# Decoder layer on one core: GpSimd's queue reordered around the y additions, softplus sums moved to VectorE

**Profiler page.** How to read it: one execution, slowest core, us unless ns; L and a number is a source line. 1 busy time by engine, 2 the same in 40 slices (tenths; PEclk the granted TensorE clock), 3 DMA queues, 4 the chain that set the end, 5 groups by cost and what they waited for, 6 DMA issues and landing times.

```text
span 1070.6 us, 11921 instructions
## 1 busy us (share of the span) xinstructions
PE 857.0 (80%) x4144; PEld 597.3 (56%) x4144; DVE 787.6 (74%) x1015; ACT 422.8 (39%) x1129; POOL 360.6 (34%) x209
## 2 busy tenths in 40 slices
PE   1356787789966689799977579999966888998898
PEld 0143255455655457455666357556754575566776
DVE  3599997888978983798978984979869843442432
ACT  2465683356632223156632224254432232343221
POOL 3023353113334574023334574123235730101122
PEclk9778965989997699899997899999988999999799
DMA  9025951111101233321101233321012332210242
GB/s 294 0 118 192 323 212 31 60 60 50 40 1 44 74 99 103 109 90 50 40 1 45 74 99 126 96 81 47 21 45 73 99 119 94 89 41 20 69 147 64
DMA packets 43995, 91.99 MB, mean 86 GB/s; under 512 B 8032, under 2 KB 19552, under 8 KB 43328
## 3 DMA queue, kind: packets, MB, share of 16 engines
q1 hardware_dynamic: 43936, 91.23, 26.0%
HBM read 76.02 MB, written 15.20 MB: 85 GB/s over the span
## 4 chain that ended last, share of the span: by engine, by line
PE 45%; DVE 33%; issue 7%; ACT 5%; POOL 3%; DMA 2%; SPq 0%; DVEq 0%; POOLq 0%; ACTq 0%
PE bank L1325 18%; DVE h L1090 9%; PE bank L1455 8%; PE bank L1581 5%; DVE v L1079 4%; DVE v L1086 4%; DVE da L1084 4%; PE bank L1468 2%; PE bank L1493 2%; DVE h L1070 2%; DVE region L1146 2%; DMA region<-in_wo 2%; POOL y L554 2%; PE bank L1635 1%; DVE region L1173 1%
## 5 line engine op out<-in xcount | busy, mean ns | idle before, releaser
L1325 PE MATMUL bank<-x_hi,w_hl 128*128 128x512 f32 x752 | 272.9, 425 | 9.4 <-DVE region L1173 9.4
L1325 PEld LDWEIGHTS bank<-x_hi,w_hl 128*128 128x128 f32 x752 | 148.0, 197 | 51.0 <-issue 19.6
L554 POOL TENSOR_TENSOR y<-y,h 128x1024 f32<-128x1024 f32 x62 | 152.3, 2457 | 57.2 <-DVE h L1090 56.8
L567 POOL TENSOR_TENSOR region<-region 128x512 f32<-128x512 f32 x52 | 93.6, 1801 | 178.0 <-ACT region L643 178.0
L1090 DVE TENSOR_TENSOR_SCAN h<-da,v 128x1024 f32<-128x1024 f32 x64 | 150.7, 2355 | 2.2
L1325 PE MATMUL bank<-x_lo,w_hl 128*128 128x512 f32 x376 | 151.7, 403 | 0.0
L643 ACT ACTIVATE region<-bank 128x512 f32<-128x512 f32 x116 | 69.0, 596 | 199.9 <-PE bank L1455 114.1
L561 POOL TENSOR_TENSOR region<-region,sm_s 128x512 f32<-128x512 f32 x32 | 36.1, 1129 | 330.8 <-DVE sm_s L1164 330.8
L1146 DVE TENSOR_TENSOR region<-bank,rope_q 128x1024 f32<-128x1024 f32 x96 | 114.9, 1221 | 24.0 <-PE bank L1325 22.0
L1455 PE MATMUL bank<-region,n_mat 128*64 128x512 f32 x512 | 119.1, 607 | 14.6 <-DVE x L1258 9.6
L764 ACT ACTIVATE region<-bank,sm_s 128x64 f32<-128x64 f32 x256 | 76.4, 324 | 74.1 <-DVE sm_s L1158 74.1
(11 more groups left out here) (177 smaller groups left out, 1291.5 us busy)
## 6 DMA issues: line engine op xcount, KB each, us to landing
w_hl<-w_split SPq DMA_DIRECT2D x52, 512.0 KB, 3.9
w_hl<-w_split SPq DMA_DIRECT2D x32, 768.0 KB, 4.4
w<-in_w SPq DMA_DIRECT2D x52, 128.0 KB, 2.2
w_split<-w_hl SPq DMA_DIRECT2D x8, 768.0 KB, 3.3
x<-in_w SPq DMA_DIRECT2D x13, 256.0 KB, 10.2
x_raw<-in_x SPq DMA_DIRECT2D x4, 512.0 KB, 4.9
region<-in_wq SPq DMA_DIRECT2D x1, 2048.0 KB, 9.7
w_split<-x_hi SPq DMA_DIRECT2D x4, 512.0 KB, 5.6
```

Source lines behind the costliest of these rows:

```text
L554: nc.gpsimd.tensor_tensor(y[:, :, :], y[:, :, :], h[:, n % SLOTS], ALU.add).then_inc(s["y_add"], 1)
L567: nc.gpsimd.tensor_tensor(act_h[:, m, :], th_f[:, m % 2, :], gw[:, m % 2, :], ALU.mult).then_inc(s["pool_act"], 1)
L1325: last = mm(b, l, r, start=i_ == 0, stop=i_ == len(pairs) - 1)
```

**Old kernel.**

| | before |
|---|---|
| time, median of 3 (range) | 1076.84 us (1076.12 to 1077.14) |
| profiled execution: time, span | 1072.59 us, 1070.6 us |
| granted TensorE clock, mean | 0.912 |
| PE busy | 857.0 us (80%) |
| DVE busy | 787.6 us (74%) |
| ACT busy | 422.8 us (39%) |
| POOL busy | 360.6 us (34%) |
| chain that ended last | PE 45%, DVE 33%, issue 7%, ACT 5%, POOL 3% |

**Reference program.**

```python
# x: (32, 64, 256), 2048 tokens. Three residual blocks, each behind a layernorm
x = x + ssm(layernorm(x))          # conv, silu, dt = softplus(...), 16 states
x = x + attention(layernorm(x), ctx)   # 16 heads, RoPE, softmax over 64 keys
x = x + moe(layernorm(x))          # 8 experts + shared, top 2, hidden 176

# in ssm, for each of 16 states n:
dA  = exp(max(dt * A[n], log(1e-38)));  v = max(dt * xc * B[n], 1e-38)
h_t = dA_t * h_(t-1) + v_t;             y = sum_n C[n] * h  +  D * xc
```

**Change tried.** On GpSimd the y addition of a unit stands before the softmax weights (`norm`) of its pair and before the gate product (`ffn_tile`) of its tile, instead of behind them; so do the last two additions at tile 7. The five softplus operations of groups 1 to 3 leave GpSimd. On VectorE `front_c` stands in the last pair, between the score maximum and the reciprocal; `front_series` begins with one more product; the masks stand behind `x3_lo(g, 1)`; the sum is in `front_dt`, behind tile 7, and the product dt*xc is `front_out`, behind tile 8. The layernorm of group 2 moves from behind pair 0 to the head of group 0's body.

```diff
-DT_AT = 8
+C_AT = HP - 1
-FILL_FRONT = {0: "ln", 5: "conv", 6: "silu", 9: "split", 11: "third_part"}
+FILL_FRONT = {0: "ln", 5: "conv", 6: "silu", 9: "split", 11: "third_part", 13: "c"}
...
 # GpSimd
-                if n == 13:
-                    front_c(1)
-                if n == 15:
-                    front_u(1)
-            front_sum(1)
             rstd(1, 0)
-            front_out(1)
             def body(g, ahead, further):
-                if further and g:
+                if further:
                     rstd(0, g + 2)
...
                 for p in range(HP):
-                    norm(g, p)
-                    if further and g == 0 and p == 0:
-                        rstd(0, g + 2)
                     for n in states(PAIR0 + p, ahead):
                         unit(g + 1, n)
-                    if further and p == 6:
-                        front_c(g + 2)
-                if further:
-                    front_u(g + 2)
+                    norm(g, p)
                 rstd(2, g)
...
-                if further:
-                    front_sum(g + 2)
                 for m in range(MT):
                     if ahead and m == TAIL_LN:
                         rstd(1, g + 1)
-                    if further and m == DT_AT + 2:
-                        front_out(g + 2)
-                    ffn_tile(g, m)
                     for n in states(TILE0 + m, ahead):
                         unit(g + 1, n)
                     if ahead and m == TAIL_C:
                         pool.wait_ge(*s.at("unit", (g + 2) * NS * UNIT_N))
                         add_y(g + 1, NS - 2)
                         add_y(g + 1, NS - 1)
+                    ffn_tile(g, m)
...
 # VectorE
+            def front_c(g):
...
+                soft.link(V.tensor_tensor(w, e, w, ALU.subtract))
+                dve.wait_ge(*s.at("act_ln", g + 1))
+                soft.mark(V.tensor_tensor(c, c, w, ALU.add))
             def front_series(g):
...
+                soft.link(V.tensor_tensor(series, series, e, ALU.mult))
+                for k in (-1 / 2, 1.0):
+                    soft.link(V.scalar_tensor_tensor(out=series, in0=series, scalar=k, in1=e, op0=ALU.add,
+                                                     op1=ALU.mult))
+            def front_masks(g):
...
             def front_dt(g):
...
+                soft.link(V.tensor_tensor(c, c, series, ALU.add))
+                soft.link(V.scalar_tensor_tensor(out=dt, in0=dt, scalar=0.0, in1=c, op0=ALU.max, op1=ALU.add))
+
+            def front_out(g):
+                soft.mark(V.tensor_tensor(u[g % 2][:, :, :], dt_[g % 2][:, :, :], xc[g % 2][:, :, :], ALU.mult))
...
             front_series(1)
+            front_masks(1)
             tail_ln(0)
             front_dt(1)
+            front_out(1)
...
-                if further and g:
+                if further:
                     front_ln(g + 2)
...
                     if p + 1 < HP:
                         products(g, p + 1)
+                    if further and p == C_AT:
+                        front_c(g + 2)
                     softmax_inv(g, p)
-                    if further and g == 0 and p == 0:
-                        front_ln(g + 2)
...
                 x3_lo(g, 1)
+                if further:
+                    front_masks(g + 2)
                 route(g)
...
+                    if further and m == TAIL_C:
+                        front_dt(g + 2)
+                    if further and m == TAIL_C + 1:
+                        front_out(g + 2)
                     if ahead and m == TAIL_LN:
                         tail_ln(g + 1)
-                    if further and m == DT_AT:
-                        front_dt(g + 2)
```

More of the change, by code:

```diff
@@ L62 @@
 SPLITS = HP + MT
-SP_C, SP_U, SP_MASK, SP_SUM, SP_DT, SP_N = 2, 3, 7, 8, 9, 10
+SP_C, SP_MASK, SP_DT, SP_N = 2, 7, 9, 10
 SMALL = 1 / 64
@@ L333, in build @@
         block = ctx.enter_context(nc.Block())
[L335 to L362, removed]
         LN_SEM = [("ln1", "pow1"), ("ln2", "pow2"), ("ln3", "pow3")]
@@ L568, in ffn_tile @@
                                         ALU.mult).then_inc(s["pool_act"], 1)
[L570 to L581, removed]
             rstd(0, 0)
@@ L1030, in front_silu @@
                                        op0=ALU.add, op1=ALU.mult).then_inc(s["xc_ready"], 1)
+            soft = Steps(dve, s, "softplus", SP_N)
             def front_split(g):
@@ L1042, in front_third_part @@
                                 ALU.subtract).then_inc(s["bc_split"], 1)
-            def front_series(g):
-                e, c, series = sp_e[:, :, :], sp_c[:, :, :], u[g % 2][:, :, :]
[L1047 to L1055, removed]
@@ L1057, in front_dt @@
-            def front_dt(g):
[L1059 to L1062, removed]
+            def front_c(g):
+                e, c, w = sp_e[:, :, :], sp_c[:, :, :], u[g % 2][:, :, :]
+                soft.start(g)
+                if g:
+                    dve.wait_ge(*s.at("act_w", g * 2))
+                else:
+                    dve.wait_ge(*s.at("act_e", 1))
+                    V.tensor_scalar(w, e, 1.0, -1.0, ALU.add, ALU.add).then_inc(s["first_w"], 1)
+                    dve.wait_ge(*s.at("first_w", 1))
+                soft.link(V.tensor_tensor(w, e, w, ALU.subtract))
+                dve.wait_ge(*s.at("act_ln", g + 1))
+                soft.mark(V.tensor_tensor(c, c, w, ALU.add))
@@ new lines, in front_series @@
+            def front_series(g):
+                e, series = sp_e[:, :, :], u[g % 2][:, :, :]
+                dve.wait_ge(*s.at("act_q", g + 1))
+                soft.link(V.tensor_tensor(series, series, e, ALU.mult))
[3 more added lines that the diff above has]
+            def front_masks(g):
+                e, c, series = sp_e[:, :, :], sp_c[:, :, :], u[g % 2][:, :, :]
+                soft.mark(V.scalar_tensor_tensor(out=series, in0=e, scalar=SMALL, in1=series, op0=ALU.is_lt,
+                                                 op1=ALU.mult))
+                soft.mark(V.scalar_tensor_tensor(out=c, in0=e, scalar=SMALL, in1=c, op0=ALU.is_ge, op1=ALU.mult))
@@ new lines, in front_dt @@
+            def front_dt(g):
+                c, series, dt = sp_c[:, :, :], u[g % 2][:, :, :], dt_[g % 2][:, :, :]
+                dve.wait_ge(*s.at("softplus", g * SP_N + SP_MASK))
+                soft.link(V.tensor_tensor(c, c, series, ALU.add))
+                soft.link(V.scalar_tensor_tensor(out=dt, in0=dt, scalar=0.0, in1=c, op0=ALU.max, op1=ALU.add))
+            def front_out(g):
+                soft.mark(V.tensor_tensor(u[g % 2][:, :, :], dt_[g % 2][:, :, :], xc[g % 2][:, :, :], ALU.mult))
@@ L1231, in _ @@
             front_third_part(0)
-            soft_c(dve, V, 0)
-            soft_u(dve, V, 0)
+            front_c(0)
             front_series(0)
-            soft_sum(dve, V, 0)
+            front_masks(0)
             front_dt(0)
-            soft_out(dve, V, 0)
+            front_out(0)
             front = {"ln": front_ln, "conv": front_conv, "silu": front_silu, "split": front_split,
-                     "third_part": front_third_part, "series": front_series, "dt": front_dt}
+                     "third_part": front_third_part, "c": front_c}
             for n in range(NS):
```

**After the run.** Run time went down by 2.3%.

The changed kernel takes 1050.23 us, the median of four runs (1049.91 to 1050.56), against 1076.48 us before in the same session: a ratio of 0.9765, with a 95% interval of 0.9738 to 0.9793. It is faster by 25 us, give or take 3. The profiled execution of before happens to lie 4 us under that kernel's median (1072.59 us), so the two traces show 21.8 us of the difference: spans of 1070.6 and 1048.8 us.

The account below looks back on a forecast made before the run. Where the change acts, VectorE and TensorE were taken to set the end by turns. Gains of 7.5, 6.6, 8 and 4 us, less 2 us in each of two groups, gave 22 us off: 1055 us, between 1041 and 1068.

Parts of the forecast that it names:

- Pair 6: Attention pair 6: at most TensorE's 3.79 us wait for the last softmax weights comes back, in two groups: 7.5 us.
- The first gate tile: First gate tile, VectorE the limit: the maximum over v falls from 2.89 to 0.68 us, in three groups: 6.6 us gained.
- the 4 us of smaller stretches: Smaller stretches in pair 0 and before routing: 4 us gained together.
- The tail: End of the expert stage: up to 3.69 us of TensorE's wait back in three groups, 11 us, of which 8 counted.
- The middle pairs: Middle attention pairs: no gain, because TensorE sets their time.
- The cost of the softplus on VectorE: VectorE gains about 6 us of work per softplus, partly in idle time; charged at 2 us in each of two groups.
- The case against: VectorE additions and gate products, some 2.5 us later per tile, cost 6 us per softplus group: about 1085 us; slower 0.08.

**Why the prediction was right, and where its sum was not.**

Forecast were 1055 us, 22 us off, because VectorE's work in SBUF would no longer run beside GpSimd. Measured were 1050.23 us. The cause was right, and it is the main cause of the outcome: the maxima, the scan and the softplus operations on VectorE, whose inputs all lie in SBUF, wait until GpSimd's operation is through (a maximum of 0.69 us took 2.84 us, a scan of 2.29 us took 4.33), and the change puts GpSimd's operations beside work that reads PSUM, or takes them off GpSimd. The means of the two maxima and the scan in a unit fell from 1023, 988 and 2355 ns to 690, 686 and 2292 ns, and the attention stretches, where this reached TensorE, became 8.6, 4.9 and 2.2 us shorter: 15.7 of the 21.8 us between the two traces. The order of GpSimd's queue carries most of it: with the y additions ahead of the softmax weights and of the gate products, and all else as before, the kernel took 1052.32 us against 1073.89; with them ahead of the softmax weights alone, 1059.57 against 1074.58.

Point by point:

- Pair 6, where the softplus correction on GpSimd stretched the maximum and the scan: put at 3.79 us in each of two groups, TensorE's wait. The score maxima of pairs 6 and 7 came 4.09 us closer together in each of the two groups. Right in size. But the softplus alone was not the reason: with the softplus left on GpSimd and only the y additions moved, the wait fell from 3.79 to 0.33 us, since the softplus then met the scan alone. Each of the two parts suffices for most of it.
- The first gate tile: put at 2.2 us in three groups. It went from 9.6 to 7.4 us in all three. But in groups 0 and 1 the y addition that left the tile now runs before the routing, beside the softplus series on VectorE. The third operation of the series took 3.25 us there, and 1.23 us in the changed kernel with the tiles in the old order; the first two (2.3 and 2.2 us) wait for GpSimd's rotation of the keys in both. The time from the end of attention to the first tile grew by 1.0 us. The prediction had counted a gain there.
- Pair 0, the other part of the 4 us of smaller stretches: the score maxima of pairs 0 and 1 came 1.2 us closer together in groups 1 and 2. In group 0 the layernorm stood between them before, so that its share cannot be told there.
- The tail, TensorE's 3.69 us for the last y addition: put at 8 us in three groups. This is the term that failed. Group 2 gave 2.3 us; in groups 0 and 1 the time from tile 7 to the next group went from 31.98 to 31.31 us and from 30.31 to 31.18 us, together nothing. Part of that is the granted clock, 1.00 in the 30.31 us and 0.95 in the other three: at the same clock some 0.7 us come back. The additions end earlier, but the softplus sum that the change places there runs beside them. In the profile after, VectorE, GpSimd and TensorE at that place:

```profile
386.35 2.01 DVE L1022 TENSOR_TENSOR fb<-fb,u 128x1024 f32<-128x1024 f32 x1
388.40 3.28 DVE L1023 SCALAR_TENSOR_TENSOR dt<-dt,fb 128x1024 f32<-128x1024 f32 x1
391.71 0.69 DVE L1137 SCALAR_TENSOR_TENSOR region<-region,bank 128x512 f32<-128x512 f32 x1
```

```profile
384.89 5.71 POOL L525 TENSOR_TENSOR y<-y,h 128x1024 f32<-128x1024 f32 x2
```

  The sum and dt take 2.01 and 3.28 us, where undisturbed they take 1.22 each; tile 8 begins 7.82 us after tile 7 on VectorE, before 3.12; and TensorE waits 2.84 us for it in place of 3.69 us for y. The prediction had seen that the two would meet and took 3 us off for all groups; in groups 0 and 1 nearly all of the gain went. The changed kernel with the tiles in the old order splits this: it took 33.2 and 33.4 us there at the same clock of 0.95, so the order returned some 2 us in each group, and the softplus operations that moved there cost some 1.3. With the sum one tile later TensorE's wait moved on to tile 10 and stayed as long (2.87 us), but the sum ran beside GpSimd there too. With the softplus left on GpSimd and the new order, TensorE also waited for tile 10, 3.41 us, behind a layernorm operation of 0.16 us that took 2.27 us beside GpSimd's product dt*xc. With the new order only group 2, which has no softplus in its tail, has no such wait. Whether a place in the tail of groups 0 and 1 exists where the softplus costs nothing stays open.
- The middle pairs, put at nothing because TensorE sets them: nearly so in group 1 (0.1 us between the score maxima of pairs 1 and 6), but 2.7 us in group 0 and 1.4 us in group 2. In group 0 the moved layernorm, which the prediction gave no term, brings as much without the new order: with the softplus and the layernorm moved and the y additions in their old place these pairs were 2.6 us shorter.
- The cost of the softplus on VectorE: charged with 4 us in two groups. At the last pair it cost nothing, as forecast: the two operations stand in a gap that VectorE had spent waiting for ScalarE. It was paid in the tail, some 1.3 us in each of two groups, as above. Before the routing it was not: that stretch took 22.3 us before, 21.2 with the softplus on VectorE and the tiles in the old order, and 23.3 with the new order, whether the softplus was on VectorE or on GpSimd.
- The case against, that the gate products run later: their tiles kept the pace of 7.2 us on VectorE, and no wait of TensorE over 0.4 us for a gate product shows in tiles 0 to 7. Its price of 1085 us does not follow from its own terms: three times 6 us on 1077 us makes 1095, and the small gain would have to be 10 us.

The sum came out near, 22 us by the forecast, 21.8 by the traces and 25 by the ratio of the times, in part by luck: the attention gave about 16 us where about 11 had been counted (7.5 and 4), and the expert stages 5 where about 11 had (6.6 and 8, less 4). The two misses cancelled.

What stays open: the shares of the two halves of the order. Alone they brought 15.0 us (pairs) and 10.9 us (tiles, with an interval of 5 to 18), together 21.6; with the softplus on VectorE, taking the tiles' half back cost about 10 us (1060.11 us), and taking the pairs' half back as well cost nothing more that can be measured (1058.91 us).

**What to carry to other kernels.**

Look for VectorE operations whose duration varies for the same shape; where the long ones end one undisturbed duration after the end of a GpSimd operation, place that GpSimd operation beside VectorE work that reads PSUM, by its position in GpSimd's queue, before moving it to VectorE. Two stretches in front of one wait are not two gains: remove the one that is easier to remove and see what is left of the wait. And work that is moved into a gap of VectorE meets whatever GpSimd does in that gap, so look at both timelines at the place it moves to.

**What the runs showed of the hardware.**

A blocked operation looks busy: VectorE's time beside GpSimd is in the duration of the operation (4.33 us for a scan of 2.29), not in the idle time before it: over all 64 scans of before the idle time is 2.2 us, and no GpSimd instruction is named for it. It goes the other way too: the gate product, 1.27 us when nothing ran beside it, took 2.9 us in most tiles with a unit, beginning beside a scan and ending about 1.1 us after it.

TensorE's granted clock moves the same stage by microseconds. The stretch before the first gate tile of group 2, with the same 34 matmuls, after the change and with the softplus sum one tile later (bounds, length, busy time of TensorE, of its weight loads, of VectorE, ScalarE and GpSimd, then the granted clock):

```profile
761.50:772.60 11.10, 7.18 (x34) 6.78 (x34) 5.84 (x14) 1.69 (x3) 8.23 (x7) 0.69 0.01 1
```

```profile
758.00:767.30 9.30, 5.38 (x34) 4.92 (x34) 5.87 (x14) 1.69 (x3) 6.99 (x7) 0.82 0.01 2
```

A granted clock of 0.69 against 0.82, means between the two levels of 1.2 and 2.4 GHz (0.5 and 1), and 1.8 us more, all of it TensorE's; both contain one wait of 2.65 us for VectorE. The tail of group 2, with the same instructions in both kernels, took 26.7 us at 1.00 before and 29.8 us at 0.89 with the order changed in the pairs alone; TensorE was busy for 23.4 and 26.5 us of it. A difference of 2 us in a single stage is therefore read as the change's only where it recurs in every trace with the same instructions (the first gate tile, 7.4 us in place of 9.6), or at the same granted clock.
